# Cross-attention with three-product queries and values in a new order of the step, and a new order of gathers, columns and gates from the search to the experts

## What was changed

What it does, by stage:

- Attention, arithmetic: queries and values are formed from split operands in three products. The weights are split once at the start (ScalarE, GpSimd), the normalised rows by ScalarE (high) and VectorE (low, `low_rows`, between two maxima), the context by ScalarE (high) and GpSimd (low).
- Attention, order: TensorE does the queries and the transposed maxima ahead of the projection; VectorE does the statistics of the next rows and the first row sums ahead of the residual; ScalarE's keys stand behind the first exponentials. ScalarE issues the moves of the high queries and of the maxima.
- Attention, transfers: the keys are moved without their zero halves, in two transfers for each term; row sums and weighted values go in two transfers each; the residual's rows are loaded again instead of being kept.
- Search: the softmax's reciprocal and its product move to VectorE behind the first prefix work; `chosen` is formed by subtracting neighbours of the prefix.
- To the experts: `columns` of the first expert stands ahead of `find_first` of the second; one stretch of filler products takes the place of two; gathers of the third, fifth and sixth expert stand ahead of the gate lookups and the first additions.

```diff
 # TensorE, queries: one plain product -> three
-                        for k in range(KD):
-                            ins = pe.matmul(query_bank[:, e * S:(e + 1) * S], wq_sb[:, k, e * P:(e + 1) * P], XNT[u][:, k, :],
-                                            start=k == 0, stop=k == KD - 1)
+                        o, own = query_bank[:, e * S:(e + 1) * S], slice(e * P, (e + 1) * P)
+                        for k in range(KD):
+                            pe.matmul(o, wqH[:, k, own], XNTH[u][:, k, :], start=k == 0, stop=False)
+                            pe.matmul(o, wqL[:, k, own], XNTH[u][:, k, :], start=False, stop=False)
+                        if e == 0:
+                            pe.wait_ge(xntl_ready, b + 1)
+                        for k in range(KD):
+                            ins = pe.matmul(o, wqH[:, k, own], XNTL[u][:, k, :], start=False, stop=k == KD - 1)
...
 # TensorE, end of the step
             max_scores(7)
+            queries()
+            maxima()
             if last == 1:
-                keep_clock(CLOCK[0])
+                keep_clock(CLOCK)
             project()
-            maxima()
-            queries()
             router_logits()
...
 # VectorE, end of the step
-            for q in range(4, NQ):
-                row_max(q)
+            row_max(4)
+            row_max(5)
+            low_rows()
+            row_max(6)
+            row_max(7)
+            rows()
+            row_sums(0)
+            low_queries()
             if last != 0:
                 residual()
-            row_sums(0)
-            low_queries()
             row_sums(1)
             if last == 0:
                 residual()
-            rows()
             low_keys()
...
 # VectorE, new
+            def low_rows():
+                b, u, j, live = batch(i, c, -2)
+                if live:
+                    dve.wait_ge(xnT_ready, b + 1)
+                    dve.tensor_tensor(XNTL[u][:, :, :], xn_bank[:, :].rearrange("p (k q) -> p k q", q=S),
+                                      XNTH[u][:, :, :].bitcast(FP32), ALU.subtract).then_inc(xntl_ready, 1)
...
 # ScalarE, the step
-            keys()
             exp(0)
             exp(1)
             values()
+            keys()
             exp(2)
             exp(3)
+            rows2()
             exp(4)
             exp(5)
             keep_pv(0, pvs0_ready)
+            context()
             exp(6)
             exp(7)
-            rows2()
+            rows()
...
             keep_pv(1, pvs1_ready)
-            rows()
+            queries()
             maxima()
-            queries()
+            move_high()
...
 # SyncE, the step
+            context()
+            rows()
+            residual()
+            row_sums(0)
             keys(2, KL, kl_ready)
             keys(0, KH, kh_ready)
             store_xn2()
             keys(1, KH, kh_ready)
-            row_sums()
-            context()
+            row_sums(1)
             store_x1()
             clear_maxima()
-            maxima()
-            rows()
-            queries(2, QH, qh_ready)
-            queries(0, QH, qh_ready)
-            queries(1, QL, ql_ready)
             attended()
+            low_queries()
...
 # GpSimd, first experts
         ranks(1, 0)
         landed(ranked[0], 1)
+        gather(1, 0)
+        landed(gathered[0], 2)
         lookup(first_rows[0], slot_table, row_of[:, 0, :], first_gated[0])
         landed(first_gated[0], 1)
-        lookup(first_rows[1], slot_table, row_of[:, 1, :], first_gated[1])
-        gather(1, 0)
-        landed(gathered[0], 2)
...
         landed(gathered[1], 2)
+        lookup(first_rows[1], slot_table, row_of[:, 1, :], first_gated[1])
+        landed(first_gated[1], 1)
+        gather(2, 0)
+        landed(gathered[0], 3)
         ranks(2, 1)
         add_up(0, 0, True)
         landed(added, 1)
-        gather(2, 0)
-        landed(gathered[0], 3)
         ranks(3, 0)
+        landed(ranked[0], 3)
+        gather(2, 1)
+        landed(gathered[1], 3)
         add_up(0, 1, False)
-        landed(added, 2)
-        gather(2, 1)
...
 # VectorE, from the search to the experts
-        dve.wait_ge(sum_ready, 4)
-        dve.reciprocal(rsm[:, :, :], tree[3]).then_inc(rsm_ready, 1)
         thr = cand[:, :].bitcast(FP32)
...
+        dve.wait_ge(c_loaded, 32)
+        columns(0, 0)
+        find_first(1)
         dve.wait_ge(ends_ready, 3)
         tiles(1)
         dve.wait_ge(row_ready, 2)
         next_rows(0, 0)
         next_rows(1, 1)
-        dve.wait_ge(c_loaded, 32)
-        find_first(1)
-        columns(0, 0)
```

More of the change, by code:

```diff
@@ L41 @@
 ROUNDS = 8
[L42 removed]
+CLOCK = 32
 ALONE = 2
@@ L87, in attention_phase @@
     XN = pair("XN", [P, TB, D], FP32)
-    XNT = pair("XNT", [P, KD, S], FP32)
+    XNTH, XNTL = pair("XNTH", [P, KD, S], FP32R), pair("XNTL", [P, KD, S], FP32R)
+    wqH, wqL, wvH, wvL = (sb(n, [P, KD, D], FP32R) for n in ("wqH", "wqL", "wvH", "wvL"))
+    CTXH, CTXL = pair("CTXH", [P, KD, M], FP32R), pair("CTXL", [P, KD, M], FP32R)
     QH, QL = sb("QH", [P, HE, S], FP32R), sb("QL", [P, HE, S], FP32R)
-    KH, KL = sb("KH", [P, HALVES, HE, M], FP32R), sb("KL", [P, HALVES, HE, M], FP32R)
+    KH, KL = sb("KH", [P, HE, M], FP32R), sb("KL", [P, HE, M], FP32R)
     QX = pair("QX", [P, HN * HE, S], FP32R)
@@ L123, in attention_phase @@
     query_bank, xn2_bank = bank[7], bank[7]
-    wk_loaded, w_loaded = sem("wk_loaded"), sem("w_loaded")
+    wk_loaded, wqv_loaded, w_loaded = sem("wk_loaded"), sem("wqv_loaded"), sem("w_loaded")
+    wh_ready, wl_ready = sem("wh_ready"), sem("wl_ready")
+    ctxh_ready, ctxl_ready, xntl_ready = sem("ctxh_ready"), sem("ctxl_ready"), sem("xntl_ready")
     x_loaded = [sem(f"x_loaded{u}") for u in range(2)]
+    xb_loaded = [sem(f"xb_loaded{u}") for u in range(2)]
     ctx_loaded = [sem(f"ctx_loaded{u}") for u in range(2)]
@@ L133, in attention_phase @@
     ones_moved = sem("ones_moved")
-    oc_moved, rc_moved = sem("oc_moved"), sem("rc_moved")
+    oc_moved, rc_moved = sem("oc_moved"), [sem(f"rc_moved{g}") for g in range(KD)]
     pool_const, dve_const, search_const = sem("pool_const"), sem("dve_const"), sem("search_const")
@@ L181, in run, with move_queries @@
             step(s // 2, s % 2)
+    def move_queries(eng, u, term, part):
+        eng.dma_start(QX[u][term:P:4, :, :].bitcast(FP32).rearrange("p (n e) q -> p n (e q)", e=HE),
+                      part[:, :, :].bitcast(FP32).rearrange("p e q -> p (e q)")).then_inc(qx_moved[u], 16)
     block = ctx.enter_context(nc.Block())
@@ L219, in attended, with row_sums @@
                 if live:
-                    hold(pvs0_ready, b + 1)
                     hold(pvs1_ready, b + 1)
                     hold(oT_ready, b)
-                    sp.dma_start(OC[:, :, :].rearrange("p g q -> p (g q)"), PVS[0:P:2, :, :]).then_inc(oc_moved, 16)
-            def row_sums():
+                    for g in range(KD):
+                        sp.dma_start(OC[:, g, :], PVS[0:P:2, g, :]).then_inc(oc_moved, 16)
+            def row_sums(g):
                 b, u, j, live = batch(i, c, 0)
                 if live:
-                    hold(pvs0_ready, b + 1)
-                    hold(pvs1_ready, b + 1)
+                    hold([pvs0_ready, pvs1_ready][g], b + 1)
                     hold(rr_ready, KD * b)
[L231 to L237, removed]
+                    sp.dma_start(RC[:, g, :], PVS[1:P:2, g, :]).then_inc(rc_moved[g], 16)
             def clear_maxima():
@@ L243, in clear_maxima, with low_queries @@
                     if known(b) and b < 2:
-                        hold(dve_const, 6)
+                        hold(dve_const, CONSTS)
                     sp.dma_start(QX[u][MAX_ROW:P:HP, :, :].bitcast(FP32), no_max[:, :]).then_inc(qx_moved[u], 16)
-            def queries(term, part, ready):
+            def low_queries():
                 b, u, j, live = batch(i, c, -2)
                 if live:
-                    hold(ready, b + 1)
+                    hold(ql_ready, b + 1)
                     hold(score_done, HN * (b - 1))
-                    sp.dma_start(QX[u][term:P:4, :, :].bitcast(FP32).rearrange("p (n e) q -> p n (e q)", e=HE),
-                                 part[:, :, :].bitcast(FP32).rearrange("p e q -> p (e q)")).then_inc(qx_moved[u], 16)
+                    move_queries(sp, u, 1, QL)
             def keys(term, part, ready):
@@ L259, in keys @@
                     hold(score_done, HN * (b - 1))
-                    sp.dma_start(KX[u][term:P:4, :, :, :, :].bitcast(FP32).rearrange("p n f e m -> p n (f e m)"),
-                                 part[:, :, :, :].bitcast(FP32).rearrange("p f e m -> p (f e m)")).then_inc(kx_moved[u], 16)
+                    if known(b) and b == 0:
+                        hold(dve_const, CONSTS)
+                    for f in range(HALVES):
+                        sp.dma_start(KX[u][HP * f + term:HP * (f + 1):4, :, f, :, :].bitcast(FP32).rearrange("p n e m -> p n (e m)"),
```

(129 more changed lines are left out.)

60 lines of the change are left out of this document (32 added, 28 removed).

## The computation

```python
x = x + xattn(layernorm(x), ctx)       # x: 32 x 256 x 256, ctx: 32 x 120 x 256
    # q, k, v = x @ Wq, y @ Wk, y @ Wv; 16 heads of 16
    # softmax(q k^T / 4) v, then @ Wp + bp
x = x + ffn(layernorm(x))
    # xn = rmsnorm(x) * norm_weight;  logits = xn @ router_weight.T + router_bias
    # probs = softmax(logits); each of 16 experts takes its 512 top tokens of 8192
    # y = gelu(xn[idx] @ fc1.T + b1) @ fc2.T + b2
    # output = sum of y * gate over a token's experts / sum of its gates
```

## Where the time went without the edit

| what | us |
|---|---|
| median of 3 runs | 1039.54 |
| lowest, highest | 1026.95, 1043.98 |
| the profiled execution | 1032.48 |
| its span | 1030.8 |
| TensorE, VectorE, ScalarE, GpSimd busy | 885.3, 771.2, 523.5, 590.7 |

### Profiler output for the unedited kernel

How to read it: one execution, slowest core, us unless ns; L and a number is a source line. 1 busy time by engine, 2 the same in 40 slices (tenths; PEclk the granted TensorE clock), 3 DMA queues, 4 the chain that set the end, 5 groups by cost and what they waited for, 6 DMA issues and landing times. The chain is left out here.

```text
span 1030.8 us, 20516 instructions
## 1 busy us (share of the span) xinstructions
PE 885.3 (86%) x6083; PEld 705.7 (68%) x6083; DVE 771.2 (75%) x1694; ACT 523.5 (51%) x953; POOL 590.7 (57%) x564
## 2 busy tenths in 40 slices
PE   3888999999999999999851117998999999999995
PEld 2656766766676676677550115887998888999985
DVE  4577888878878887888558876697778777787742
ACT  1455565556556555555416503454555556655531
POOL 3245556656566665656634145556787777766435
PEclk9889999999999999999875558998999999999998
DMA  4345555555655555565323104345676566664433
GB/s 146 127 162 185 187 201 195 206 196 180 230 181 198 201 201 200 180 231 178 122 81 121 38 23 144 123 143 152 155 167 169 158 177 171 158 155 132 124 67 41
DMA packets 110062, 159.95 MB, mean 155 GB/s; under 512 B 19380, under 2 KB 76980, under 8 KB 109896
## 3 DMA queue, kind: packets, MB, share of 16 engines
q1 hardware_dynamic: 94408, 133.78, 37.7%
q0 software_dynamic: 15616, 25.70, 11.8%
HBM read 66.55 MB, written 26.28 MB: 90 GB/s over the span
## 5 line engine op out<-in xcount | busy, mean ns | idle before, releaser
L557 DVE TENSOR_REDUCE NM<-bank 128x4 f32<-128x480 f32 x256 | 159.6, 656 | 54.5 <-PE bank L710 53.7
L396 ACT ACTIVATE PT<-bank 120x512 f32<-120x512 f32 x256 | 138.9, 595 | 65.9 <-PE bank L735 65.0
L337 POOL TENSOR_SCALAR XN<-X,mv,rstd 128x256 f32<-128x256 f32 x126 | 152.9, 1221 | 6.6 <-POOL rstd L332 5.8
L1622 PE MATMUL bank<-W2H,HH 128*128 128x256 f32 x512 | 146.6, 286 | 2.0 <-issue 2.0
L1624 PE MATMUL bank<-W2H,HL 128*128 128x256 f32 x512 | 145.4, 284 | 0.0
L1623 PE MATMUL bank<-W2L,HH 128*128 128x256 f32 x512 | 145.3, 284 | 0.0
L1076 POOL DMA_INDIRECT out_dram<-C,IO x60 | 112.1, 1869 | 52.2 <-issue 30.9
L1351 DVE TENSOR_TENSOR HL<-hf,HH 128x512 fp32r<-128x512 f32 x128 | 87.5, 690 | 49.8 <-ACT HH L1506 49.3
L510 DVE RECIPROCAL RR<-RC 128x256 f32<-128x256 f32 x64 | 111.3, 1741 | 10.8 <-DMA RC<-PVS 10.8
L710 PEld LDWEIGHTS bank<-KX,QX 128*128 128x128 f32 x512 | 73.0, 195 | 61.1 <-issue 29.1
L710 PE MATMUL bank<-KX,QX 128*128 128x240 f32 x512 | 104.1, 317 | 9.5 <-issue 5.0
(11 more groups left out here) (191 smaller groups left out, 1863.4 us busy)
## 6 DMA issues: line engine op xcount, KB each, us to landing
QX<-QH SPq DMA_DIRECT2D x64, 256.0 KB
W<-w1T_dram SPq DMA_DIRECT2D x16, 1024.0 KB, 5.4
W<-w2T_dram SPq DMA_DIRECT2D x16, 1024.0 KB
KX<-KH SPq DMA_DIRECT2D x64, 240.0 KB, 2.3
X<-x_dram SPq DMA_DIRECT2D x32, 256.0 KB, 2.7
QX<-QL SPq DMA_DIRECT2D x32, 256.0 KB
RC<-PVS SPq DMA_DIRECT2D x32, 256.0 KB, 2.4
OC<-PVS SPq DMA_DIRECT2D x32, 256.0 KB, 2.6
```

The costliest lines, as they stand in the source:

```text
L337: ins = pool.tensor_scalar(dst[:, t, :], src[:, t, :], mv[:, t, 0:1], rstd[:, t:t + 1], ALU.subtract, ALU.mult)
L396: act.activation(PT[u][0:M, HE * k:HE * (k + 1), :], score_bank(b, k // 2)[k % 2][0:M, :], ACT.Exp, scale=SCALE) \
L557: dve.tensor_reduce(NM[u][:, t, :].rearrange("p (f n e) -> p n e f", n=HN, e=HE)[:, n, :, :], smax_bank[q % 2][:, 0:4 * M].rearrange("p (e ...
L1622: pe.matmul(o, wh, xh, start=first, stop=False)
```

## Forecast, written ahead of the run

The prediction took a batch-to-batch chain through the queries' low part to bound attention. Attention about 25 us, experts 6 and search 0.5, less 2 at the start, gave about 30 off 1,037: 1,007 us, between 988 and 1,028.

## On the chip

Change in run time: +1.6%.

The changed kernel takes 1060.28 us (median of 10, 1043.10 to 1065.47), the one before 1036.12 (median of 10). The ratio, 1.0164 with a 95% interval of 1.0097 to 1.0230, leaves out executions over 1.5% above the fastest of their kernel (half of the changed kernel's), so it is nearer to 1 than the ratio of the two medians, 1.023. By it the kernel is 1.6% slower, where 3% less was forecast. The profiled execution took 1056.09 us, its span is 1054.4.

The account below looks back on a forecast made before the run.

Parts of the forecast that it names:

- 25 of them in attention: Attention half: batches at 14.2 us instead of 15.00, about 25 us saved over some 31 steps.
- The loop: Attention: chain from queries' products through low part, its move, maxima and projection to the addition, 15.00 us a batch.
- the low part over 1 us earlier: Attention: queries end about 2 us earlier in the step, their low part over 1 us earlier.
- a batch then takes 14.2 us: Attention: expected time of one batch after the change, down from 15.00 us.
- The other side: Attention: VectorE and ScalarE become the limits, batch 15.3 us, whole 1,045 us; chance of a slower kernel 0.04.
- the 0.8 us forecast: Attention: expected saving per batch, 14.2 us against 15.00.
- 1.4 forecast: Attention, queries on TensorE: twelve split products take about 1.4 us, where eight plain passes fill 1.89.
- 6 us forecast: Experts: the gather goes ahead of the first scatter-add, ending TensorE's wait and lower clock; about 6 us saved.
- one wait of 3.85 us: Experts: TensorE waits 3.85 us for a gather behind the first scatter-add, then works some microseconds at the lower clock.
- a loss of 2 us: Start: splitting two weights costs about 2 us.
- a gain of 0.5: Search: a reciprocal leaves the path, 0.5 us; earlier first columns and a later second gather count as nothing.

## Review

### Why the prediction was wrong

It foresaw a faster kernel, by about 30 us, 25 of them in attention. The main cause of the measured loss is SyncE's list of transfers, which became the loop that sets the time of a batch: with the move of the queries' low part merely put ahead of those of the weighted values in that list, the kernel took 1020.6 us, 0.984 of the one before, where the change as made is at 1.016.

- **The loop was found, one member was left out.** The prediction named the chain from the queries' products over their low part and its move to the next batch's maximum products. It expected the low part over 1 us earlier, and that was right: it ended 5.06 us after the last maximum before (340.39 to 335.33, that is 350.33 less a batch) and 3.37 after (257.04 to 253.67). The step that failed is the next one, that a batch then takes 14.2 us: it let the move start when its data is ready and put the wait for SyncE's list at nothing. Before the change the move started 0.25 us behind the data (340.64), after it 1.97 (259.01). The 1.7 us won on VectorE and TensorE were given back in front of the move, to a tenth.
- **Why SyncE was late.** Summed over one batch, its issues held it for 7.3 us before (fourteen transfers) and 9.4 after (seventeen), although the queries' high part and the maxima had gone to ScalarE. The keys without their zero halves are fewer bytes, but two transfers that hold SyncE for about 1.2 us together in place of one of 0.55. The list is released by the first half of the weighted values (ready at 249.26, first issue at 249.49), ends with the low queries at 259.01, their move lands 3.0 us later, and from the first maximum product to the next first issue are 2.95 us (246.54 to 249.49), since the products that lead to the weighted values stand behind it on TensorE: 9.5, 3.0 and 2.95 make 15.5, of the 15.7 of this batch. The Trainium skill ("DMA: Bandwidth & Descriptors", "Issuing engines are not separate DMA queues") says that issuing from several engines saves only the sequencer's time, "which is usually small relative to the DMA itself". For one transfer the trace agrees: the low queries' move is issued in 0.56 us and lands 3.0 after its start. The seventeen of a batch together hold SyncE for 9.4 us of 15.7, and that decided.
- **What tells the list from VectorE and from bytes.** With the low part formed 1.7 us earlier on VectorE alone, the kernel took 1051.7 us (1.016): the part lay ready for 3.9 us before SyncE issued it. With the weighted values in one transfer of the same bytes, 1038.3 us (1.004): one issue less, and the move started 1.04 us behind its data instead of 1.97.
- **The lower clock is a part of it that varies.** The prediction saw no wait on TensorE in attention and so no fall of its clock. In the profiled execution of the changed kernel the granted clock fell to the 1.2 GHz level in six of twenty batches, behind waits of 1.04 to 1.38 us; a batch took 14.2 to 15.7 us without and 17.2 to 19.7 with a fall, 16.05 in the mean. With nine idle products in the wait the clock stayed at its upper level and a batch took 15.54 us; the kernel before needs 15.04. By these two executions the clock is half of the loss. But the same attention ahead of the old search and experts, with nothing in the wait, fell in two of twenty batches and took 15.49, and the kernel with idle products as a whole, 1048.5 us (1.010, interval 1.004 to 1.016), is not clearly faster than without (1.016, 1.010 to 1.023). About 0.5 us a batch stays with few falls or none, as the 15.5 of the list alone has it; what the falls add differs from one execution to another.
- **The other side was named with the wrong engines.** The prediction's strongest way to a loss was VectorE or ScalarE at 15.3 us a batch. Neither was the limit: with the one swap in SyncE's list VectorE kept its extra subtraction and ScalarE its issues, and a batch took 14.55 us. That is 0.5 of the 0.8 us forecast, so the rest of the sum in attention had the right direction and was too large; the twelve products of the queries took 1.5 us (from 252.24 to the next product at 253.73) against 1.4 forecast.
- **Experts: 6 us forecast, none seen.** The prediction removed one wait of 3.85 us by putting a gather first, and did not walk the rest of GpSimd's list. TensorE came 3.75 us earlier to the experts (23.67 us from the first `spread` product to the first layer, 27.42 before) and then stood 9.37 for another gather, the fourth expert's, whose indices were ready at about 690.6 and which GpSimd issued at 701.20 behind ranks that it does not need. The new order even made it later: 79.4 us behind the first `spread` product, 76.5 before. With that gather put first as well as the swap in SyncE's list, TensorE waited 1.77 for it and then 9.90 for VectorE, which itself waited for the later ranks; the kernel was no faster than with the swap alone (0.9845 against 0.9841). With the old search and experts the changed kernel stood at 1.014 against 1.016, within both intervals, so whether this half won or lost stays open.
- **Start and search.** For the start a loss of 2 us was forecast and for the search a gain of 0.5. The 8th batch ended 2.3 us later than before in the profiled execution, but with the same attention code the first batch ended at 66.6 us in one execution and at 69.5 in another (61.5 in the kernel before), so the size of the first cannot be told; from the 28th batch to the first `spread` product the new attention took 128.0 us with the new search and 128.4 with the old, one execution each (131.9 in the kernel before).

### What to carry to other kernels

A queue that only issues transfers is an engine with an in-order list: add up what its entries hold it for, and look at what stands ahead of the one that closes the loop between steps, before saying that data ready earlier moves anything. Splitting a transfer to save bytes or to release a half earlier costs a second issue (here 1.2 us for two against 0.55, and 1.54 against 0.56), and the order of the list can matter more than the whole rest of a change: here one swap turned a loss of 1.6% into a gain of 1.6%. When a wait is taken off a serial list of lookups, walk the list to the next wait; it may only move.

### What the runs showed of the hardware that was not expected

- Half the bytes of keys (twice 60 KB against 240 KB) in two transfers held SyncE for 1.2 us where the whole, with its zero halves, held it for 0.55; the weighted values, the same bytes, for 1.54 in two and for 0.56 to 0.59 in one.
- Waits of TensorE of 0.5 to 1.4 us ahead of a batch's first maximum product brought the granted clock down only in some batches: in six of the profiled execution, behind waits of 1.04 to 1.38, and not behind others of 1.23 and 1.28. Where the wait for this move was 0.35 to 0.92 us (one transfer for the weighted values) or about 0.2 where there was one (the kernel before), the granted clock from 175 to 450 was 1.00.
- The same attention code had six falls of the clock in twenty batches in one execution and two in another: 16.05 and 15.49 us a batch.
- The second half, from the search's first `spread` product on, took 427.65 us in one execution and 435.5 in another with the code of before, and 431.8 to 439.0 in five with the changed code.
